# A transformer block in hyperbolic space on one core: banks of scores and products in one ring, first two groups interleaved

## Chip, cores and metric

One core of a Trainium2 chip. The metric is the device time of one execution in microseconds, lower is better.

## What is computed

x is 2 x 1024 tokens of 256 numbers; cond is 2 x 256. With D = 256, 16 heads of 16, and 1024 hidden numbers:

```python
def logmap0(x): n = _norm(x); return arctanh(clip(n, EPS, MAX)) * x / n
def expmap0(v): n = _norm(v); return tanh(n) * v / n
def plin(x, w, b): return expmap0(logmap0(x) @ w + b)
...
ada = t_emb @ w_ada + b_ada            # six vectors of D per batch
xn = layer_norm(logmap0(x)); xm = expmap0(xn * (1 + sc_msa) + sh_msa)
q, k, v = (_to_heads(plin(xm, w, b)) for w, b in ...)
attn = softmax(einsum('bhqd,bhkd->bhqk', logmap0(q), logmap0(k)) / sqrt(HD))
out_h = expmap0(attn @ logmap0(v))
attn_out = plin(_from_heads(out_h), w_o, b_o)
x = mobius_add(residual, expmap0(g_msa * logmap0(attn_out)))
xm = expmap0(layer_norm(logmap0(x)) * (1 + sc_mlp) + sh_mlp)
ff = plin(plin(xm, w_f1, b_f1), w_f2, b_f2)
return x_in + mobius_add(x, expmap0(g_mlp * logmap0(ff)))
```

Since logmap0 undoes expmap0 but for a clipped norm, the kernel works with plain vectors and a factor for each row. The two feed-forward weights have no nonlinearity between them but such a factor, so they are folded once: F = W1 W2 and G = W1 W1^T (which gives the norm of the hidden row).

## The kernel before

Five engine programs are written out by hand as lists of jobs: PE_AT, ACT_AT, DVE_ORDER, POOL_ORDER, SP_ORDER (lines 116 to 153). Each engine takes its jobs strictly in the order of its list, and semaphores join them. PE_AT and ACT_AT give what stands in the head (before the first exponential) and behind exponential n; in PE_AT, jobs ahead of a "|" stand before the sums of that place.

Head. ada.0 to ada.5 (L651) are the modulation. Tokens go in chunks of 256 (two tiles of 128; chunks 0 to 3 are batch 0, chunks 4 to 7 batch 1). For a chunk: u (VectorE, L891) normalises and modulates; u_first, u_rest or u_sq (ScalarE, L562 to L569) squares it, and GpSimd makes the clip from that (L446 to L453); uT (TensorE, L701) transposes u into a bank, which ScalarE (chunks 0 to 3, L570) or VectorE (L903) copies to uT in memory; za, zv and zb (L707 to L721) are the products with the weights of q, k and v; VectorE drains each with its bias (L906); split squares them on ScalarE (L582) and makes factors for each head on VectorE (L926); parts (L944) writes float16 high and low parts of q and k, after which SyncE transposes them by DMA into kT and qT, two instructions for a tile (L504, L505); on GpSimd or VectorE the values go to v1, whose 17th column holds ones. foldT (L661, transposes of W1), foldF (L671), foldP (L685) and foldB (L695) make F, G and the row for the bias, drained by ScalarE (L572 to L581).

Loop. Sixteen groups (batch, half of the queries, four heads), each with eight key tiles of 128. A key tile has two units (two heads each): TensorE makes their scores (L722 to L743, two matmuls in half the array each) in a slot of two banks, ScalarE takes the exponential of 1024 columns (L588 to L594) into a ring of three key tiles, and TensorE makes sums of the four heads (L744 to L757, four matmuls, a column quarter each) two key tiles later, in an accumulator bank, 0 or 1 by the group's parity. heads (VectorE, L979) transposes and divides a finished accumulator. Four groups make a half of a batch (a "layer unit" of 512 tokens); then y (product with W_o, L758), mid and x1 steps on VectorE and GpSimd, u2T (transposes, L767), ffG and ffF (products with G and F, L771), end steps, and the output is stored. These jobs stand between the exponentials of later groups. The last layer unit has the tail to itself.

PSUM has eight banks: two (wk_ps) are the accumulators, six (sc_ps) the three slots of scores. Slot of exponential n is n % 3. In the loop every product goes into the accumulator bank that the newest group doesn't use; take (L629) waits until that bank's last user was drained. w2w1 and b1_sb, which the folds read, lie in the ring of probabilities. So the first scores wait until the banks 2 to 7 are drained of all head jobs:

```python
bank = {"head": lambda: BANKS[kind](n), "loop": lambda: 1 - g % 2, "tail": lambda: TAIL_BANKS[kind] + n % 2}[state]()
...
if n >= BUFFERS:
    pe.wait_ge(probs_ready, n - BUFFERS + 1)
```

Of the kernel before, what the change touches and what calls it, by code (L numbers as in the profile page):

```python
# [1232 lines left out]
```

## Time and profile before

| | us |
|---|---|
| median of 2 runs | 436.85 (435.41 to 438.3) |
| the profiled execution | 436.14 |
| its span in the profile | 434.3 |
| first exponential starts | 72.84 |
| last exponential ends | 371.87 |
| TensorE, VectorE, ScalarE, GpSimd busy | 345.9, 317.7, 282.5, 70.4 |

The profile shows one execution. Busy time of an engine is the union of its instructions. A row of the timeline is a run of like instructions of one engine: start, duration, engine, line of the kernel, operation, tiles, and in brackets the idle time before it with the instruction that ended it. PEld is TensorE's weight load. Lines 1156 to 1164 are those of helpers that every step uses.

### The profile page before, as it was taken

How to read it: one execution, taken by the hardware profiler on the slowest of the kernel's cores; microseconds unless marked ns; L12 is line 12 of the kernel's file. 1: busy time of each engine (PE TensorE's matmuls, PEld its weight loads, DVE VectorE, ACT ScalarE, POOL GpSimd, SP SyncE). 2: the span in 40 equal slices, each digit the busy share in tenths (PEclk: the TensorE clock that was granted, in tenths of full speed). 3: DMA queues.
4: the chain of work that ended last, by engine and by line, in shares of the span. 5: the costliest groups of instructions: out<-in, count | busy, mean ns of one | idle time of the engine just before them, and what ended most of it. 6: DMA issues, size and time to landing. Idle time of an engine off the chain costs nothing.

```text
span 434.3 us, 6237 instructions
## 1 busy us (share of the span) xinstructions
PE 345.9 (80%) x2027; PEld 123.5 (28%) x2027; DVE 317.7 (73%) x1116; ACT 282.5 (65%) x395; POOL 70.4 (16%) x197
## 2 busy tenths in 40 slices
PE   0988996689989899898989999989999899710640
PEld 0344462113132332212422311431311251310530
DVE  3879989962947599798398749557658729669886
ACT  1051324798979768799579799949799948230130
POOL 1031101121010101311305041222130220400000
PEclk9999999999999999999999999999999999765595
DMA  8940554320060505000004200000100000000001
GB/s 280 387 142 2 97 97 90 64 42 2 1 98 0 98 0 100 1 2 0 2 0 63 84 2 2 0 2 1 50 0 2 2 2 0 14 37 0 0 1 48
DMA packets 38384, 19.67 MB, mean 45 GB/s; under 512 B 34512, under 2 KB 35792, under 8 KB 38224
## 3 DMA queue, kind: packets, MB, share of 16 engines
q1 hardware_dynamic: 37344, 16.78, 16.1%
q10 hardware_dynamic: 1008, 2.49, 1.8%
q8 instruction: 16, 0.26, 0.2%
q14 instruction: 16, 0.13, 0.1%
HBM read 8.79 MB, written 2.10 MB: 25 GB/s over the span
## 4 chain that ended last, share of the span: by engine, by line
DVE 34%; PE 30%; ACT 18%; issue 13%; DMA 3%; SPq 1%; POOL 0%; DVEq 0%; POOLq 0%
ACT probs L593 15%; PE wk_ps L639 12%; PE wk_ps L754 7%; PE sc_ps L639 6%; DVE small L1164 5%; PE sc_ps L740 4%; DVE proj L1164 3%; DVE small L1156 3%; DVE small L932 3%; DVE proj L1156 2%; DMA qT<-in_w_ada 2%; DVE parts L1156 2%; DVE qT L1164 2%; DVE lay L1164 2%; DVE parts L958 2%
## 5 line engine op out<-in xcount | busy, mean ns | idle before, releaser
L593 ACT ACTIVATE probs<-sc_ps 128x1024 f32<-128x1024 f32 x256 | 240.3, 1118 | 39.9 <-PE sc_ps L740 39.8
L754 PE MATMUL wk_ps<-probs,v 128*17 128x512 f32 x1024 | 135.6, 601 | 3.4 <-DVE proj L1164 1.3
L740 PE MATMUL sc_ps<-qT,kT 64*128 64x512 f16 x512 | 91.9, 386 | 18.5 <-DMA kT<-parts 4.5
L740 PEld LDWEIGHTS sc_ps<-qT,kT 64*128 64x128 f16 x512 | 21.7, 93 | 145.1 <-ACT probs L593 111.7
L1156 POOL TENSOR_TENSOR small<-small 128x4 f32<-128x4 f32 (+2 forms) x113 | 44.2, 400 | 72.0 <-DVE small L1156 49.0
L1160 POOL TENSOR_SCALAR small<-small 128x4 f32<-128x4 f32 (+3 forms) x40 | 10.7, 267 | 186.2 <-DVE small L787 73.4
L639 PE MATMUL wk_ps<-wqkv_sb,proj 128*128 128x256 f32 (+1 forms) x112 | 38.5, 484 | 1.8 <-ACT proj L558 1.5
L1164 DVE SCALAR_TENSOR_TENSOR small<-small 128x4 f32<-128x4 f32 (+3 forms) x156 | 30.0, 195 | 5.1
L1164 DVE SCALAR_TENSOR_TENSOR proj<-wk_ps,small,bqkv_sb 128x256 f32<-128x256 f32 (+1 forms) x28 | 15.7, 591 | 23.6 <-PE wk_ps L639 19.4
L754 PEld LDWEIGHTS wk_ps<-probs,v 128*17 128x17 f32 x1024 | 17.1, 95 | 42.0 <-issue 34.0
L639 PEld LDWEIGHTS wk_ps<-wqkv_sb,proj 128*128 128x128 f32 x112 | 20.0, 189 | 18.7 <-issue 11.8
L1156 DVE TENSOR_TENSOR small<-small 128x4 f32<-128x4 f32 (+2 forms) x125 | 20.7, 176 | 3.4
L639 PE MATMUL sc_ps<-qT,small 128*128 128x512 f32 x24 | 12.9, 695 | 12.4 <-DMA qT<-in_w_ada 11.8
L647 PE MATMUL sc_ps<-identf,lay 128*128 128x128 f32 x8 | 2.0, 428 | 23.7 <-DVE lay L1164 23.7
L552 ACT ACTIVATE lay<-qT 128x256 f32<-128x256 f32 x12 | 4.9, 406 | 22.4 <-DVE qT L1164 22.0
L985 DVE STREAM_TRANSPOSE attn<-wk_ps 128x512 f32<-128x512 f32 x16 | 11.4, 713 | 9.3 <-PE wk_ps L754 9.1
L639 PE MATMUL wk_ps<-fg,v 128*128 128x256 f32 x64 | 15.8, 390 | 2.0 <-DVE qT L1090 1.3
L552 ACT ACTIVATE qT<-lay 128x256 f32<-128x256 f32 x16 | 6.9, 533 | 13.6 <-DVE lay L1164 13.6
L1080 DVE CUSTOM_DVE_ANT_0 mods<-lay,wk_ps 128x256 f32<-128x256 f32 x12 | 5.0, 420 | 14.0 <-issue 7.1
L587 ACT ACTIVATE lay<-proj 128x768 f32<-128x768 f32 x8 | 6.4, 837 | 13.5 <-DVE proj L1164 13.5
L787 DVE CUSTOM_DVE_ANT_0 mods<-qT 128x256 f32<-128x256 f32 x36 | 14.3, 423 | 0.8
L1156 POOL TENSOR_TENSOR v<-proj,small 128x256 f32<-128x256 f32 x8 | 7.7, 977 | 43.4 <-DVE small L1164 43.4
(111 smaller groups left out, 429.0 us busy)
## 6 DMA issues: line engine op xcount, KB each, us to landing
out_x<-lay SPq DMA_DIRECT2D x4, 512.0 KB, 2.6
x_sb<-in_x SPq DMA_DIRECT2D x3, 512.0 KB, 17.8
qT<-in_w_ada SPq DMA_DIRECT2D x3, 512.0 KB, 12.1
attn<-in_w_f SPq DMA_DIRECT2D x1, 1024.0 KB, 16.8
probs<-in_w_f SPq DMA_DIRECT2D x1, 1024.0 KB, 19.2
...
```

Of the source, the lines that this page charges most:

```text
L552: return act.activation(junk, a, ACT.Square, accum_out=total)
L593: act.activation(probs[:, kt % RING, 2 * (n % 2):2 * (n % 2) + 2], sc_ps[:, n % BUFFERS], ACT.Exp, scale=1.0 / math.sqrt(HD)).then_inc(pro ...
L639: mm = pe.matmul(o, lhs(k), rhs(k), start=(k == 0), stop=(k == KD - 1))
L740: mm = pe.matmul(sc_ps[:, n % BUFFERS, j], kT[rows, b, 2 * hg + n % 2, P * kt:P * (kt + 1)], qT[rows, b, 2 * hg + n % 2, QW * qh:QW * (qh ...
L754: mm = pe.matmul(wk_ps[32 * j:32 * j + HD + 1, g % 2], v1[:, TB * b + kt, HG * hg + j], probs[:, n % RING, j], start=(kt == 0), stop=(kt = ...
L787: return dve.tensor_tensor_reduce(junk, a, a, 1.0, 0.0, ALU.mult, ALU.add, total)
L932: link(dve.tensor_reduce(ss[:, 3 * H * t:3 * H * (t + 1)], sqs[n][:, t].rearrange("p (h e) -> p h e", e=HD), AX_X, ALU.add))
L958: his.append(mark(dve.tensor_copy(parts[:, H * t:H * (t + 1), 0], z[:, t, D * s:D * (s + 1)].rearrange("p (h e) -> p h e", e=HD))))
L985: dve.transpose(by_query, wk_ps[:, n % 2]).then_inc(bank_free[n % 2], 1)
L1156: return self.eng.tensor_tensor(o, a, b, op)
L1160: return self.eng.tensor_scalar(o, a, s1, None, op1)
L1164: return self.eng.scalar_tensor_tensor(o, a, s, b, op1, op2)
```

## The change

1. The first two groups go through key tiles together: 0 to 3 of group 0, 0 to 3 of group 1, 4 and 5 of each, 6 and 7 of each. So both accumulators are open during the first 32 exponentials.
2. Which bank a job gets is planned (bank_plan). In the loop and the tail, the jobs listed in IN_SPARE use the accumulator bank that isn't open, where there is one; all others take a slot of two banks out of the ring of three, as a pair (uT with za, zv with zb, two of a kind otherwise), chosen by least recent use, and held until 3 exponentials later. An exponential's slot is planned in the same way (SLOT). The waits of TensorE name exactly the last users of the banks (BEFORE).
3. W2 and b1 have buffers of their own (w2_sb, b1_sb); the transposed W1 lies in the values of batch 1 (w1T). The values of chunk 4, the ones column of that half (now set by GpSimd before u_sq.4) and heads.0 wait for foldB.
4. foldF and foldP are done as two sets of 256 or fewer columns instead of 512.
5. The orders of all engines but SyncE are new: foldT.0 to foldT.3 stand ahead of ada.4 and uT.0, foldF.0 ahead of za.1, foldP.0 and foldF.1 ahead of za.2; zv.3 and zb.3 stand behind exponentials 2 and 5, and split.3 on ScalarE behind 5; chunks 4 to 7 and y.0, y.1 begin 5 to 20 exponentials later.

```diff
+def key_tile_order():
+
+
+    first = [(g, kt) for part in (range(0, 4), range(4, 6), range(6, KT)) for g in range(2) for kt in part]
+    return first + [(g, kt) for g in range(2, GROUPS) for kt in range(KT)]
+
+
+ORDER = key_tile_order()
...
 PE_AT = {
-    HEAD: "ada.0 ada.1 ada.2 ada.3 ada.4 foldT.0 uT.0 za.0 zv.0 zb.0 foldT.1 foldT.2 foldT.3 ada.5 uT.1 za.1"
-        " zv.1 zb.1 foldF.0 uT.2 foldP.0 za.2 zv.2 zb.2 uT.3 foldF.1 za.3 zv.3 foldB.0 zb.3",
-    22: "uT.4", 24: "za.4", 28: "zv.4 |", 30: "zb.4 |", 44: "uT.5 |", 46: "za.5 |", 48: "zv.5 |", 50: "zb.5 |",
-    64: "uT.6 | za.6", 66: "zv.6 | zb.6", 69: "y.0", 73: "y.1", 78: "uT.7", 80: "za.7", 83: "zv.7", 86: "zb.7 |",
-    109: "u2T.0", 110: "u2T.1", 112: "ffG.0 |", 113: "ffG.1", 114: "ffF.0", 116: "ffF.1 |", 136: "y.2", 138: "y.3",
-    173: "u2T.2", 174: "u2T.3", 176: "ffG.2 |", 177: "ffG.3", 178: "ffF.2 ffF.3", 198: "y.4", 202: "y.5 |",
-    236: "u2T.4 u2T.5", 238: "ffG.4 |", 239: "ffG.5", 240: "ffF.4", 242: "ffF.5 |",
+    HEAD: "ada.0 ada.1 ada.2 ada.3 foldT.0 foldT.1 foldT.2 foldT.3 ada.4 uT.0 za.0 zv.0 zb.0 ada.5 uT.1 foldF.0"
+        " za.1 zv.1 zb.1 uT.2 foldP.0 foldF.1 za.2 zv.2 zb.2 uT.3 foldB.0 za.3",
+    2: "zv.3", 5: "zb.3", 32: "uT.4", 34: "za.4", 36: "zv.4 |", 38: "zb.4 |", 52: "uT.5", 54: "za.5",
+    56: "zv.5 zb.5 |", 70: "y.0 uT.6 y.1", 74: "za.6 |", 77: "zv.6", 78: "zb.6 |", 96: "uT.7", 100: "za.7",
+    102: "zv.7 zb.7", 106: "u2T.0 u2T.1", 108: "ffG.0", 110: "ffG.1 |", 114: "ffF.0", 116: "ffF.1 |", 135: "y.2",
+    139: "y.3", 174: "u2T.2", 177: "u2T.3 ffG.2 ffG.3", 180: "ffF.2 ffF.3 |", 197: "y.4", 201: "y.5",
...
 ACT_AT = {
-    HEAD: "u_first.0 uT.0 u_rest.0 foldT.0 split.0 foldT.1 foldT.2 foldT.3 uT.1 split.1 foldF.0 uT.2 foldP.0"
-        " uT.3 split.2 foldF.1 foldB.0 split.3",
-    23: "u_sq.4", 30: "split.4", 44: "u_sq.5", 50: "split.5", 61: "u_sq.6", 66: "split.6", 77: "u_sq.7",
-    85: "split.7", 86: "mid_tanh.0", 110: "u2_sq.0", 130: "end_tanh.0", 150: "mid_tanh.1", 175: "u2_sq.4",
-    193: "end_tanh.1", 213: "mid_tanh.2", 235: "u2_sq.8",
+    HEAD: "foldT.0 foldT.1 foldT.2 foldT.3 u_first.0 uT.0 u_rest.0 split.0 uT.1 foldF.0 split.1 foldP.0 uT.2"
+        " foldF.1 uT.3 split.2 foldB.0",
+    5: "split.3", 33: "u_sq.4", 38: "split.4", 52: "u_sq.5", 56: "split.5", 70: "u_sq.6", 78: "split.6",
...
+    " split.3 parts.3 x_stats.1 x_norm.1 u.4 heads.0 uT.4 za.4 heads.1 zv.4 zb.4 split.4 parts.4 u.5"
+    " heads.2 uT.5 za.5 zv.5 zb.5 split.5 parts.5 heads.3 u.6 uT.6 y.0 y.1 gy.0 mid_sq.0 mid_sq.1 za.6"
+    " mid_sq.2 zv.6 mid_sq.3 zb.6 split.6 parts.6 heads.4 u.7 x1.0 uT.7 x1_norm.0 za.7 zv.7 zb.7 u2.0"
+    " u2T.0 u2T.1 heads.5 ffG.0 split.7 ffG.1 heads.6 ffF.0 ffF.1 end_y.0 end_sq.0 end_sq.1 end_sq.2"
+    " end_sq.3 heads.7 parts.7 end_tanh.0 y.2 y.3 gy.1 mid_sq.4 mid_sq.5 mid_sq.6 mid_sq.7 heads.8 x1.1"
+    " x1_norm.1 heads.9 u2.1 u2T.2 u2T.3 ffG.2 ffG.3 heads.10 ffF.2 ffF.3 end_y.1 end_sq.4 end_sq.5"
...
+HOLD = 3
+IN_SPARE = frozenset(words(
+    "ada.4 ffF.2 ffF.5 ffG.1 ffG.3 ffG.5 ffG.7 foldB.0 foldP.0 u2T.2 u2T.3 u2T.7 uT.0 uT.1 uT.3 uT.4 uT.5"
+    " uT.6 uT.7 y.2 y.4 za.0 za.1 za.3 za.4 za.5 za.6 zb.0 zb.1 zb.2 zb.4 zb.5 zb.6 zv.0 zv.1"))
+
+
+def bank_plan():
+
+
+    use, before, slot_of = {}, {}, {}
+    freed, filled, user = [0] * 8, [0] * 8, [[] for _ in range(8)]
+    used, holder, until = [0] * BUFFERS, [None] * BUFFERS, [0] * BUFFERS
+    exps, count, newest, open_ = 0, 0, 0, [False] * 2
+
+    def pick():
+        able = [i for i in range(BUFFERS) if holder[i] is None]
+        return min(able, key=lambda i: used[i]) if able else min(range(BUFFERS), key=lambda i: until[i])
+
     for kind, n in JOBS["pe"]:
-        if (kind, n) == ("exp", 0):
-            state, before = "loop", list(freed)
-        if kind == "sums" and ORDER[n][1] == 0:
-            g = ORDER[n][0]
-            at["sums", g] = (g % 2, freed[g % 2], None)
-            freed[g % 2] += 1
-        if kind in BANKS:
-            bank = {"head": lambda: BANKS[kind](n), "loop": lambda: 1 - g % 2, "tail": lambda: TAIL_BANKS[kind] + n % 2
-                    }[state]()
-            at[kind, n] = (bank, freed[bank], filled[bank])
+        count += 1
+        if kind == "exp":
+            exps = n + 1
+            for i in range(BUFFERS):
+                if holder[i] is not None and until[i] <= n:
+                    holder[i] = None
+            i = pick()
+            holder[i], used[i], slot_of[n] = None, count, i
+            two = (SCORES + 2 * i, SCORES + 2 * i + 1)
+            before[kind, n] = sorted({job for bank in two for job in user[bank]})
+            for bank in two:
+                user[bank] = [("exp", n)]
+        elif kind == "sums":
+            g, kt = ORDER[n]
+            bank = g % 2
+            if kt == 0:
+                use[kind, g], before[kind, g], user[bank] = (bank, freed[bank], None), user[bank], [(kind, g)]
+                freed[bank] += 1
+                newest = g
+            open_[bank] = kt < KT - 1
+        elif kind in BANKS:
+            if exps == 0:
+                bank = BANKS[kind](n)
+            elif (kind, n) in IN_SPARE and not open_[1 - newest % 2]:
+                bank = 1 - newest % 2
+            else:
+                name, member = PAIRS.get(kind, (kind, None))
+                pair = (name, n if member is not None else n // 2)
+                member = n % 2 if member is None else member
+                if pair not in holder:
+                    i = pick()
+                    holder[i] = pair
+                i = holder.index(pair)
+                until[i], used[i] = exps + HOLD, count
+                bank = SCORES + 2 * i + member
+            use[kind, n], before[kind, n], user[bank] = (bank, freed[bank], filled[bank]), user[bank], [(kind, n)]
             freed[bank] += 1
             filled[bank] += 1
-        if (kind, n) == ("sums", UNITS // KTU - 1):
-            state = "tail"
-    return at, before
-
-
-BANK_USE, HEAD_USES = uses_of_banks()
+    return use, before, slot_of
+
+
+BANK_USE, BEFORE, SLOT = bank_plan()
...
-        w2w1 = pr[:, 0:4096].rearrange("p (f n) -> p f n", f=KF)
-        b1_sb = pr[:, 4096:4096 + FF]
+        w1T = v1[:, TB:].rearrange("p t h e -> p (t h e)")[:, 0:KF * D].rearrange("p (f n) -> p f n", f=KF)
...
+                if kind == "u_sq" and n == TB // CH:
+                    drained(pool, "foldB", 0)
+                    pool.memset(v1[:, TB:, :, HD:HD + 1], 1.0).then_inc(consts, 1)
...
-                bank, use, _ = BANK_USE[key, n]
-                if use:
-                    pe.wait_ge(bank_free[bank], use)
-                return banks[bank], bank_full[bank]
+                for kind, i in BEFORE[key, n]:
+                    if kind == "exp":
+                        pe.wait_ge(probs_ready, i + 1)
+                    else:
+                        drained(pe, kind, i)
+                if key == "exp":
+                    return None
+                return banks[BANK_USE[key, n][0]], bank_full[BANK_USE[key, n][0]]
...
-                    for part in (slice(0, 2 * D),) if n == 0 else (slice(0, D), slice(D + P, 2 * D)):
+                        for i in range(KF // 2):
+                            drained(pe, "foldT", i)
+
+                    for o, rhs in ((bank[:, 0:D], w2_sb), (bank[:, D + P * n:2 * D], w1T[:, :, P * n:D])):
                         for f in range(KF):
-                            mm = pe.matmul(bank[:, part], w2w1[:, f, D + P * n:D + P * (n + 1)], w2w1[:, f, part],
+                            mm = pe.matmul(o, w1T[:, f, P * n:P * (n + 1)], rhs[:, f],
                                            start=(f == 0), stop=(f == KF - 1))
...
-                    if n >= BUFFERS:
-                        pe.wait_ge(probs_ready, n - BUFFERS + 1)
+                    take("exp", n)
                     for j in range(2):
                         rows = slice(64 * j, 64 * (j + 1))
-                        mm = pe.matmul(sc_ps[:, n % BUFFERS, j], kT[rows, b, 2 * hg + n % 2, P * kt:P * (kt + 1)],
+                        mm = pe.matmul(sc_ps[:, SLOT[n], j], kT[rows, b, 2 * hg + n % 2, P * kt:P * (kt + 1)],
```

## Rows read from the trace of the kernel before

**Rows 1.** The page: busy time of each engine, and the chain that ended last

```profile
PE 345.9 (80%) x2027; PEld 123.5 (28%) x2027; DVE 317.7 (73%) x1116; ACT 282.5 (65%) x395; POOL 70.4 (16%) x197
...
DVE 34%; PE 30%; ACT 18%; issue 13%; DMA 3%; SPq 1%; POOL 0%; DVEq 0%; POOLq 0%
```

**Rows 2.** Busy time of each engine (x instructions) by stage, clock, DMA, GB/s

```profile
core 0: us, PE busy (x) PEld busy (x) DVE busy (x) ACT busy (x) POOL busy (x), PEclk, DMA share, GB/s
72.84:98.54 25.70, 19.92 (x140) 3.77 (x136) 20.96 (x82) 22.43 (x25) 4.93 (x8) 0.93 0.36 68
98.54:371.87 273.33, 252.96 (x1638) 75.87 (x1634) 189.56 (x638) 230.58 (x287) 52.75 (x158) 1.00 0.11 20
371.87:434.30 62.43, 18.90 (x64) 14.25 (x64) 48.50 (x215) 10.85 (x48) 2.15 (x10) 0.63 0.04 17
```

**Rows 3.** Waits: who waited for whom, us in total, times, longest

```profile
ACT probs L593 <- PE sc_ps L740: 39.8, 32, 5.1
```

**Rows 4.** Timeline of ScalarE and TensorE in the loop

```profile
324.23 20.39 ACT L593 ACTIVATE probs<-sc_ps 128x1024 f32<-128x1024 f32 x22
344.11 0.81 ACT L552 ACTIVATE qT<-lay 128x256 f32<-128x256 f32 x1
...
291.03 0.60 PE L740 MATMUL sc_ps<-qT,kT 64*128 64x512 f16 x4
292.55 0.60 PE L740 MATMUL sc_ps<-qT,kT 64*128 64x512 f16 x4
...
126.29 0.61 PE L740 MATMUL sc_ps<-qT,kT 64*128 64x512 f16 x4
126.83 1.99 PE L639 MATMUL wk_ps<-wqkv_sb,proj 128*128 128x256 f32 x8
129.74 0.60 PE L740 MATMUL sc_ps<-qT,kT 64*128 64x512 f16 x4
```

**Rows 5.** DMA issue of W1, and timeline of the head and first exponentials

```profile
attn<-in_w_f SPq DMA_DIRECT2D x1, 1024.0 KB, 16.8
...
4.59 0.48 SPq L491 DMA_DIRECT2D attn<-in_w_f  x1
...
20.42 0.42 ACT L552 ACTIVATE lay<-kT 128x256 f32<-128x256 f32 x1 [14.43 <-DVE kT L1164]
...
26.39 0.75 DVE L1164 SCALAR_TENSOR_TENSOR proj<-wk_ps,small,bqkv_sb 128x512 f32<-128x512 f32 x1 [0.86 <-issue]
...
30.66 1.09 PE L669 MATMUL sc_ps<-identf,attn 128*128 128x128 f32 x8 [0.92 <-DVE proj L1164]
32.71 0.60 ACT L558 ACTIVATE probs<-sc_ps 128x512 f32<-128x512 f32 x1 [0.26 <-PE sc_ps L669]
...
41.73 7.03 PE L679 MATMUL sc_ps<-probs 128*128 128x512 f32 x16
...
59.36 1.94 DVE L932 TENSOR_REDUCE small<-lay 128x48 f32<-128x768 f32 x2 [1.52 <-ACT lay L587]
59.80 1.33 SPq L505 DMA_TRANSPOSE qT<-parts  x1
...
72.84 4.69 ACT L593 ACTIVATE probs<-sc_ps 128x1024 f32<-128x1024 f32 x5
...
82.60 1.23 SPq L504 DMA_TRANSPOSE kT<-parts  x1
...
85.99 0.39 PE L740 MATMUL sc_ps<-qT,kT 64*128 64x512 f16 x2 [3.50 <-DMA kT<-parts]
```

**Rows 6.** The bursts of products: TensorE, ScalarE, and busy time by stage

```profile
287.20 1.97 PE L639 MATMUL wk_ps<-fg,v 128*128 128x256 f32 x8 [0.93 <-DVE qT L1090]
...
289.53 11.20 ACT L593 ACTIVATE probs<-sc_ps 128x1024 f32<-128x1024 f32 x12 [5.10 <-PE sc_ps L740]
...
110.00:184.00 74.00, 68.60 (x422) 20.74 (x414) 56.97 (x158) 59.52 (x76) 7.07 (x16) 1.00 0.26 44
184.00:204.00 20.00, 17.55 (x125) 3.54 (x125) 18.03 (x75) 20.00 (x23) 3.97 (x16) 1.00 0.00 1
204.00:222.00 18.00, 16.15 (x98) 7.61 (x96) 9.39 (x30) 10.24 (x19) 4.24 (x12) 1.00 0.01 1
...
278.00:290.00 12.00, 10.73 (x56) 6.05 (x55) 3.21 (x11) 5.29 (x13) 4.24 (x12) 1.00 0.00 0
...
344.00:360.00 16.00, 14.39 (x88) 7.57 (x88) 5.79 (x19) 9.01 (x17) 4.24 (x12) 1.00 0.01 2
```

More of the change, by code:

```diff
@@ L206 @@
                "end_tanh")
-def uses_of_banks():
-    at, freed, filled, state, g, before = {}, [0] * 8, [0] * 8, "head", 0, None
-    for kind, n in JOBS["pe"]:
-        if (kind, n) == ("exp", 0):
-            state, before = "loop", list(freed)
-        if kind == "sums" and ORDER[n][1] == 0:
-            g = ORDER[n][0]
-            at["sums", g] = (g % 2, freed[g % 2], None)
-            freed[g % 2] += 1
-        if kind in BANKS:
-            bank = {"head": lambda: BANKS[kind](n), "loop": lambda: 1 - g % 2, "tail": lambda: TAIL_BANKS[kind] + n % 2
-                    }[state]()
-            at[kind, n] = (bank, freed[bank], filled[bank])
+PAIRS = {"uT": ("uT", 0), "za": ("uT", 1), "zv": ("zv", 0), "zb": ("zv", 1), "foldF": ("foldF", None),
+         "foldP": ("foldP", 0), "foldB": ("foldP", 1)}
@@ L327, in build @@
         st1 = cols(2 * UT).rearrange("p (t s) -> p t s", s=2)
-        wk_ps = ctx.enter_context(nc.psum_tensor("wk_ps", [P, 2, 512], F32))
+        acc_ps = ctx.enter_context(nc.psum_tensor("acc_ps", [P, 2, QW], F32))
         sc_ps = ctx.enter_context(nc.psum_tensor("sc_ps", [P, BUFFERS, 2, QW], F32))
-        banks = [wk_ps[:, 0], wk_ps[:, 1]] + [sc_ps[:, i, j] for i in range(BUFFERS) for j in range(2)]
+        banks = [acc_ps[:, 0], acc_ps[:, 1]] + [sc_ps[:, i, j] for i in range(BUFFERS) for j in range(2)]
         ld_x = [sem(f"ld_x{i}") for i in range(4)]
@@ L572, in _ @@
                 elif kind == "foldT":
[L573 removed]
+                    copy(w1T[:, 2 * n:2 * n + 2].rearrange("p f n -> p (f n)"), kind, n)
                 elif kind == "foldF":
@@ L689, in _ @@
                     pe.wait_ge(ld_b1c, 16)
-                    for f in range(KF):
-                        j = f % 4
-                        mm = pe.matmul(bank[32 * j:32 * (j + 1)], b1c_sb[:, f:f + 1].to_broadcast([P, 32]), w2w1[:, f],
-                                       start=(f < 4), stop=(f >= 4), tile_position=(0, 32 * j))
+                    for i, rhs in enumerate((w2_sb, w1T)):
+                        for f in range(KF):
+                            j = f % 4
+                            mm = pe.matmul(bank[32 * j:32 * (j + 1), D * i:D * (i + 1)],
+                                           b1c_sb[:, f:f + 1].to_broadcast([P, 32]), rhs[:, f],
+                                           start=(f < 4), stop=(f >= 4), tile_position=(0, 32 * j))
                     mm.then_inc(filled, 1)
@@ L725, in _ @@
                     b, qh, hg = group(g)
-                    if n == 0:
-                        for i in range(SCORES, 8):
-                            pe.wait_ge(bank_free[i], HEAD_USES[i])
                     if n % KTU == 0 and hg == 0:
@@ L750, in _ @@
                         take("sums", g)
+                    if g == GROUPS // 2 and kt == 0:
+                        pe.wait_ge(consts, 4)
                     if g in (0, GROUPS // 2) and kt % CH == 0:
@@ L772, in _ @@
                     if n == 0:
-                        drained(pe, "foldB", 0)
+                        for i in range(2):
+                            drained(pe, "foldF", i)
                     drained(pe, "u2T", n)
@@ L972, in _ @@
                     if n >= TB // CH:
+                        if n == TB // CH:
+                            drained(dve, "foldB", 0)
                         values = [tt(v1[:, CH * n + t, :, 0:HD],
```

24 lines of the change are left out of this document (13 added, 11 removed), and 21 rows, old and new, of tables (DVE_ORDER, PE_AT, POOL_ORDER).

## Prediction

> **What bounds the kernel now.** I read the page first (the engines' shares and the chain that ended last), then the busy time by stage, then the waits, then the timelines of ScalarE and TensorE side by side. No engine is full over the span: TensorE 80%, VectorE 73%, ScalarE 65%, and the chain changes hands between VectorE, TensorE and ScalarE [rows 1]. So it has to be read by stage. There are three: a head up to the first exponential at 72.84 us, a loop of 256 exponentials up to 371.87 us, and a tail of 62.4 us in which VectorE is busy 48.5 us [rows 2]. The two stretches of the loop in rows 2 split it after 24 exponentials; in the second, of 273.3 us, ScalarE is busy 230.6 us and idle 42.7 [rows 2]. It waits 39.8 us for scores, in 32 pieces [rows 3]. The reader is to see in the timelines that two paces alternate. Where TensorE has nothing else to do, 22 exponentials take 344.11 - 324.23 = 19.88 us, 0.904 each, so ScalarE needs 1.81 us for a key tile (two exponentials) [rows 4]. Where TensorE has to catch up, it starts a new pair of scores every 1.52 us (291.03, 292.55) [rows 4]; that is its own need for a key tile, 0.29 less than ScalarE's. With one product of a projection in between, two pairs of scores start 129.74 - 126.29 = 3.45 us apart [rows 4], so a product costs TensorE 1.93 us. TensorE gains only 0.29 us per key tile on ScalarE, so each product pushes up to 1.93 - 0.29 = 1.64 us of idle time into ScalarE. Some 30 products and 10 groups of transposes (0.6 us) stand in the loop. TensorE's need there is then 128 x 1.52 + 30 x 1.93 + 10 x 0.6 = 258 us, ScalarE's 128 x 1.81 = 232 us plus about 21 us of its other work (273.3 us less 232 exponentials at 0.904, less 42.7 us of idle). Both are well under 299: the loop is bound by TensorE in bursts and by ScalarE between them, and could become shorter by some 40 us at most.
>
> **The change, part by part.** The sum is made against the profiled execution (434.3 us of span and 1.84 around it, 436.14); the median of the runs shown is 0.7 above that, and a measurement of this kernel tells about 2% (8.7 us) from no change.
>
> *Folds put first.* The four transposes of the first folding (foldT) now stand ahead of ada.4 and uT.0 on TensorE and ahead of the squares u_first.0 on ScalarE. The weights that they read land at 4.59 + 16.8 = 21.4 us, and the four took 30.66 to 33.31 = 2.65 us with their copies [rows 5]. So ScalarE is free at about 24.0 us instead of 20.42, when it began the squares [rows 5]. Behind it wait the clip on GpSimd, the copy of uT.0 and za.0. The copy then ends at about 25.7 and za.0 at 27.8 us, where VectorE took it at 26.39 [rows 5]; +1.5 us for all that follows on VectorE, which is the bound of the head (between 0 and +3.6).
>
> *Folds split and moved.* foldF.0 as two 256-wide sets costs what the 512-wide one does (7.03 us [rows 5]; I take 0, at most 1). It moves ahead of za.1, which VectorE doesn't want before 44.4: hidden. foldP.0 and foldF.1 (together about 7.5 us) now stand ahead of za.2, so zb.2 ends near 60 us while VectorE wants it at 58.8, and the copy of uT.3 still precedes the squares of split.2 as it did when VectorE waited 1.52 us for them [rows 5]: I take +1.2 more, 2.7 together for the third chunk. The memory of folded weights and the later fill of the ones column cost nothing: GpSimd idles most of that time.
>
> *Softmax starts earlier.* The first two groups are interleaved, so sixteen exponentials need only key tiles 0 to 3 (eight did before). The last of these transposes is issued at 59.80 + 1.33 = 61.1 us; a transposition lands 2.2 us after its issue ends (82.60 + 1.23 against the scores at 85.99) [rows 5]. With the slip of 1.5 that is 64.8 us, and za.3, the last product that stays ahead of them, is done by then. First exponential at about 65.2 instead of 72.84 us. After exponential 5 ScalarE meets split.3, whose input VectorE gives only after parts.2, at about 74.7 us: exponential 6 starts near 75.6. Then 18 more take 16.3 us: 24 are done at 92 us, and key tile 7, due at 91.3, doesn't stop them. Before, the 24 took until 98.54 [rows 2], with a wait of 3.50 us on TensorE for a transposed tile [rows 5]. Gain 6 us (9.5 if split.3 comes in time, 2 if the chunks slip by another 4).
>
> *Waits on one spare bank gone.* In the loop every product went through the one idle accumulator bank, and the next had to wait until VectorE had drained it: ffF.3 starts at 287.20 after an idle 0.93 us and ScalarE idles 5.10 us in one piece [rows 6]. TensorE isn't busy for 1.85, 1.27 and 1.61 us of the three bursts of the second half-layer and for 5.4 of 110 to 184 us, of which about 3.8 stand before products [rows 6]. Together 8.5 us. With products in slots of the score ring these go. I take -8.5; the ends are 0 (if the wait only moves to the slot) and -20 (if freely placed products also let ScalarE work through half of its waits of [rows 3]).
>
> *The ring loses a slot.* 23 of the loop's products and transposes are not on the list for the spare bank, in 17 holds of a slot. No row shows a ring of two slots. Two slots still sustain ScalarE's pace: scores of 0.39 us and sums of about 1 us fit into the 1.81. But TensorE can't run ahead, so a hold costs from nothing to one exponential, 17 x 0.904 = 15.4 us. Most of the idle time per product is there already (1.64 of 1.93 is not covered by running ahead), so I take a sixth, +2.5.
>
> *parts.7 behind heads.7.* The last key tiles of batch 1 now wait for the end of group 7 (exponential 130) and are needed at 140 and 142. heads.7 and parts.7 take some 7 us on VectorE, the transposition 3.4 [rows 5], the ten exponentials 9 and two products between them 3: 0 to +3, I take +1. Tail: same work, same dependences, 0 (within 1); its products only have other banks.
>
> Sum: 436.14 - 6 - 8.5 + 2.5 + 1 = 425.1, with the 0.7 up to the median 425.8.
>
> A rule speaks against the change. TensorE's wait for a drained bank before ffF.3 is only 0.93 us [rows 6]. The Trainium skill (TensorE: Matmul & The Clock Gate, section "HAM oscillation — how this bites in real kernels") reports that in a matmul kernel whose loops had been reordered to keep TensorE fed, a second PSUM buffer gave no further gain. By it the two terms on banks would be nothing, and the sum would be the second rival below.
>
> **The rivals.**
> *Better than that: placement pays too.* TensorE's 258 us need and an earlier start leave room. If half of ScalarE's 39.8 us [rows 3] go as well as the head's 6, and the ring costs little: 436.85 - 6 - 20 = 411. For it: products no longer wait in one file, and a due time can be met. Against: the bursts still have three or four products within a few key tiles, and 1.64 each is arithmetic, not a wait.
> *The loop gains nothing.* TensorE was busy 16.15 of 18 us and 14.39 of 16 in the bursts [rows 6], so the banks were hardly the limit, and what they gave back goes to the ring. Only the start remains: 436.85 - 6 = 431.
> *Slower: the slots come back late.* VectorE drains products in its own fixed order, behind work of other steps; it is busy 18.0 us of 20 from 184 to 204 us [rows 6]. If it comes to a product later than three exponentials (2.7 us) after its end, the score that needs the slot waits in TensorE's queue and everything behind it does, sums included. Then the 8.5 us are not gained, only moved, and all 17 holds cost a full exponential: 436.85 - 6 + 15.4 = 446. For it: za waits for a clip on GpSimd, y and ffG for norms. Against: those steps keep the spare bank more than the slots.
>
> **How the numbers follow.** Forecast 0.45 (own range 418 to 431), placement pays too 0.15, the loop gains nothing 0.28, slots late 0.12. The range reaches from 411 to 440: below it is part of the first rival, above it most of the last, with about 2 in 10 outside. Faster by over 2% is below 428.1: most of the forecast (0.38), the first rival (0.15) and a little of the second: 0.54. Slower by over 2% is above 445.6: 0.08. Within 2%: 0.38.
>
> **What would show it.** The first exponential at 63 to 67 us and a gap on ScalarE before split.3; the end of exponential 24 near 92 us; ScalarE's wait for scores down from 39.8 to about 30 us; no single wait over 3 us in the bursts of ffG and ffF; the last exponential over near 361 us; a tail of 62 us. It is wrong if the first exponential comes after 69 us (the folds cost more), if weight loads of the scores wait longer for VectorE than before (slots late), or if the loop from the first to the last exponential still takes some 299 us or more.

## The result, and the profile after

The changed kernel takes 418.19 us (median of 11 runs, 415.61 to 419.42) against 435.74 us (10 runs) for the kernel before, run beside it: a ratio of 0.9586, interval 0.9558 to 0.9613. That is 17.5 us less, where 11 were forecast. Times are medians; one of the four runs of late_orders_before, told below, lay 1.6% above the fastest of that kernel, and its ratio and interval leave it out. The profiled execution has a span of 415.3 us. The page's busy times, and the stages cut where rows 2 cut them (first exponential, 24 of them done, last one over, end; counted by the mean step, the cuts lie up to 0.3 us early):

```profile
PE 341.6 (82%) x2059; PEld 127.6 (31%) x2059; DVE 316.9 (76%) x1116; ACT 281.9 (68%) x395; POOL 69.2 (17%) x198
```

```profile
68.00:93.83 25.83, 23.73 (x150) 6.40 (x146) 24.11 (x83) 23.64 (x26) 4.30 (x4) 0.94 0.46 79
93.83:354.85 261.02, 250.47 (x1638) 77.41 (x1638) 194.27 (x659) 230.23 (x287) 55.37 (x165) 1.00 0.11 22
354.85:415.30 60.45, 16.72 (x64) 12.69 (x64) 48.49 (x215) 10.99 (x48) 2.15 (x10) 0.67 0.04 18
```

Beside [rows 2]: the second stretch went from 273.3 to 261.0 us. TensorE is busy 2.5 us less in it (252.96 to 250.47), and not busy for 10.6 us where it was 20.4 (273.33 - 252.96). So of 12.3 us, 9.8 are idle time of TensorE that went. ScalarE's wait for scores, 39.8 before [rows 3], is now

```profile
ACT probs L640 <- PE sc_ps L791: 32.1, 26, 5.0
```

The head, in the timelines of the changed kernel (start, duration, engine, line, and in brackets the idle time before and its releaser; L640 is the exponential, L634 the squares of split, L791 scores, L690 products):

```profile
23.24 1.09 ACT L605 ACTIVATE v<-sc_ps 128x512 f32<-128x512 f32 x2 [17.32 <-PE sc_ps L720]
24.58 1.08 ACT L605 ACTIVATE v<-sc_ps 128x512 f32<-128x512 f32 x2 [0.26 <-PE sc_ps L720]
25.56 0.41 ACT L599 ACTIVATE lay<-kT 128x256 f32<-128x256 f32 x1
...
30.02 0.75 DVE L1222 SCALAR_TENSOR_TENSOR proj<-acc_ps,small,bqkv_sb 128x512 f32<-128x512 f32 x1 [5.08 <-PE acc_ps L690]
...
59.98 1.23 SPq L548 DMA_TRANSPOSE kT<-parts  x1
...
64.01 1.33 SPq L549 DMA_TRANSPOSE qT<-parts  x1
...
67.57 1.18 PE L791 MATMUL sc_ps<-qT,kT 64*128 64x512 f16 x6 [2.68 <-DMA qT<-parts]
...
68.00 2.85 ACT L640 ACTIVATE probs<-sc_ps 128x1024 f32<-128x1024 f32 x3 [3.20 <-PE sc_ps L791]
...
69.07 3.08 PE L690 MATMUL sc_ps<-wqkv_sb,proj 128*128 128x256 f32 x8 [0.32 <-ACT probs L640]
...
72.52 2.85 ACT L640 ACTIVATE probs<-sc_ps 128x1024 f32<-128x1024 f32 x3 [1.67 <-PE sc_ps L791]
75.54 0.84 ACT L634 ACTIVATE lay<-proj 128x768 f32<-128x768 f32 x1 [0.17 <-DVE proj L1222]
76.73 0.84 ACT L634 ACTIVATE lay<-proj 128x768 f32<-128x768 f32 x1 [0.35 <-DVE proj L1222]
77.48 24.90 ACT L640 ACTIVATE probs<-sc_ps 128x1024 f32<-128x1024 f32 x27
```

The reader is to see that the four copies of foldT now stand ahead of the squares (25.56 where [rows 5] has 20.42), that za.0 reaches VectorE at 30.02 instead of 26.39, that everything of chunk 1 slips by as much (its last transposition is issued at 64.01, 59.80 before), and that the first exponential is nevertheless 4.8 us earlier, with 27 of them in one piece after split.3. Between exponentials 2 and 3 ScalarE waits 1.67 us. There TensorE makes zv.3, which takes 3.08 us (row of 69.07); the granted clock from 67.9 to 71.3 us is 0.50, the lower of its two levels, 1.2 and 2.4 GHz. Ahead of the first scores TensorE had waited 2.68 us for the transposed tiles.

Where the time went is best seen from the start of every exponential. Counted off in ScalarE's timelines (within a run of like rows by its mean step), in us, with the experiments told below:

| start of exponential | 0 | 12 | 24 | 32 | 48 | 64 | 96 | 128 | 160 | 208 | 240 | 255 |
|---|---|---|---|---|---|---|---|---|---|---|---|---|
| before | 72.8 | 86.4 | 99.3 | 110.5 | 127.6 | 147.5 | 192.0 | 231.0 | 263.2 | 318.7 | 352.7 | 370.8 |
| changed | 68.0 | 82.9 | 93.9 | 101.1 | 121.2 | 141.0 | 178.4 | 218.8 | 250.5 | 303.7 | 335.2 | 353.9 |
| before_plan | 72.4 | 86.1 | 101.2 | 112.8 | 130.0 | 149.8 | 195.4 | 234.1 | 266.2 | 320.4 | 357.0 | 374.6 |
| no_interleave | 67.3 | 90.8 | 103.9 | 111.2 | 130.7 | 150.4 | 187.8 | 228.2 | 259.9 | 313.2 | 344.6 | 363.3 |
| late_orders_before | 67.3 | 82.2 | 93.1 | 100.4 | 120.4 | 140.2 | 177.7 | 218.0 | 250.2 | 304.3 | 340.7 | 358.3 |
| places_before | 67.8 | 84.5 | 95.4 | 102.7 | 133.8 | 153.6 | 199.2 | 237.9 | 270.0 | 324.2 | 360.7 | 378.3 |

The lead of the changed kernel is 5.4 us at exponential 24, 12.2 at 128 and 16.9 at the last; the tail adds 2.0. Most of what is gained behind 24 comes between 64 and 96 (44.5 us before, 37.4 now). TensorE's waits of over 0.15 us in the second stretch say what went: 9.5 us ended by VectorE before, 0.6 now, and 2.2 us ended by an exponential before, 1.3 now.

A burst of the changed kernel, TensorE (L690 are products, L698 transposes, L791 scores; the sums between them are left out), and ScalarE's longest wait:

```profile
331.89 1.99 PE L690 MATMUL sc_ps<-fg,v 128*128 128x256 f32 x8
333.82 0.61 PE L791 MATMUL sc_ps<-qT,kT 64*128 64x512 f16 x4
334.36 1.99 PE L690 MATMUL acc_ps<-fg,v 128*128 128x256 f32 x8
336.19 1.89 PE L690 MATMUL sc_ps<-fg,v 128*128 128x256 f32 x8
337.92 1.89 PE L690 MATMUL acc_ps<-fg,v 128*128 128x256 f32 x8
340.72 0.60 PE L791 MATMUL sc_ps<-qT,kT 64*128 64x512 f16 x4
```

```profile
341.15 13.86 ACT L640 ACTIVATE probs<-sc_ps 128x1024 f32<-128x1024 f32 x15 [4.96 <-PE sc_ps L791]
```

Three products follow each other in different banks (sc_ps, acc_ps) with no wait, and the next scores stand at once behind them. ScalarE still idles 4.96 us here: the burst is work, not waiting.

### The profile page after: what moved, and what is told of

Same layout as the page of the kernel before. It is cut to its first block, busy times and chain, and to the rows that moved or that the text cites. A ratio compares the mean times of both kernels' runs of the same rounds, so it can differ in the third digit from the quotient of the medians.

```text
span 415.3 us, 6325 instructions
## 1 busy us (share of the span) xinstructions
PE 341.6 (82%) x2059; PEld 127.6 (31%) x2059; DVE 316.9 (76%) x1116; ACT 281.9 (68%) x395; POOL 69.2 (17%) x198
## 4 chain that ended last, share of the span: by engine, by line
PE 42%; ACT 21%; DVE 20%; issue 12%; DMA 3%; SPq 1%; POOL 1%; DVEq 0%; POOLq 0%
ACT probs L640 18%; PE sc_ps L690 15%; PE acc_ps L807 9%; PE acc_ps L690 8%; PE sc_ps L791 7%; DVE small L1222 3%; DVE small L1214 2%; DMA qT<-in_w_ada 2%; PE sc_ps L732 2%; DVE proj L1222 1%; DVE qT L1222 1%; DVE proj L1214 1%; DVE lay L1222 1%; PE acc_ps L698 1%; DVE parts L1214 1%
## 5 line engine op out<-in xcount | busy, mean ns | idle before, releaser
L640 ACT ACTIVATE probs<-sc_ps 128x1024 f32<-128x1024 f32 x256 | 239.3, 1124 | 32.4 <-PE sc_ps L791 32.1
L807 PE MATMUL acc_ps<-probs,v 128*17 128x512 f32 x1024 | 134.7, 598 | 0.9 <-ACT probs L640 0.8
L791 PE MATMUL sc_ps<-qT,kT 64*128 64x512 f16 x512 | 91.9, 386 | 13.5 <-ACT probs L640 2.8
L791 PEld LDWEIGHTS sc_ps<-qT,kT 64*128 64x128 f16 x512 | 22.7, 93 | 140.6 <-ACT probs L640 112.7
L1218 POOL TENSOR_SCALAR small<-small 128x4 f32<-128x4 f32 (+3 forms) x40 | 10.2, 256 | 177.8 <-DVE small L841 66.3
L807 PEld LDWEIGHTS acc_ps<-probs,v 128*17 128x17 f32 x1024 | 17.0, 95 | 38.5 <-issue 31.1
L690 PE MATMUL acc_ps<-wqkv_sb,proj 128*128 128x512 f32 (+1 forms) x64 | 24.7, 523 | 0.8 <-ACT proj L605 0.8
L690 PE MATMUL sc_ps<-qT,small 128*128 128x512 f32 x24 | 13.8, 728 | 11.9 <-DMA qT<-in_w_ada 11.0
L698 PE MATMUL sc_ps<-identf,lay 128*128 128x128 f32 x20 | 3.3, 310 | 23.7 <-DVE lay L1222 23.7
L690 PE MATMUL sc_ps<-wqkv_sb,proj 128*128 128x256 f32 (+1 forms) x64 | 22.4, 490 | 0.3 <-ACT probs L640 0.3
L1222 DVE SCALAR_TENSOR_TENSOR proj<-acc_ps,small,bqkv_sb 128x512 f32<-128x512 f32 (+1 forms) x16 | 9.9, 646 | 15.4 <-PE acc_ps L690 12.3
L1043 DVE STREAM_TRANSPOSE attn<-acc_ps 128x512 f32<-128x512 f32 x16 | 11.4, 712 | 12.8 <-PE acc_ps L807 12.4
L690 PE MATMUL sc_ps<-wo_sb,attn 128*128 128x256 f32 x48 | 13.0, 423 | 2.4 <-DVE attn L1056 2.3
L690 PEld LDWEIGHTS sc_ps<-wqkv_sb,proj 128*128 128x128 f32 x64 | 12.4, 202 | 8.3 <-issue 5.0
L690 PEld LDWEIGHTS acc_ps<-wqkv_sb,proj 128*128 128x128 f32 x64 | 11.5, 189 | 11.1 <-issue 8.2
```

Source lines behind the costliest of these rows:

```text
L640: act.activation(probs[:, kt % RING, 2 * (n % 2):2 * (n % 2) + 2], sc_ps[:, SLOT[n]], ACT.Exp, scale=1.0 / math.sqrt(HD)).then_inc(probs_r ...
L690: mm = pe.matmul(o, lhs(k), rhs(k), start=(k == 0), stop=(k == KD - 1))
L698: mm = pe.transpose(bank[:, P * i:P * (i + 1)], tile[:, P * k:P * (k + 1)], identf[:])
L791: mm = pe.matmul(sc_ps[:, SLOT[n], j], kT[rows, b, 2 * hg + n % 2, P * kt:P * (kt + 1)], qT[rows, b, 2 * hg + n % 2, QW * qh:QW * (qh + 1) ...
L807: mm = pe.matmul(acc_ps[32 * j:32 * j + HD + 1, g % 2], v1[:, TB * b + kt, HG * hg + j], probs[:, n % RING, j], start=(kt == 0), stop=(kt ...
L1043: dve.transpose(by_query, acc_ps[:, n % 2]).then_inc(bank_free[n % 2], 1)
```

## The experiments

**before_plan**: the kernel before, with bank_plan, take and SLOT of the change, all orders kept.

```diff
-BANK_USE, HEAD_USES = uses_of_banks()
+BANK_USE, BEFORE, SLOT = bank_plan()
...
-                    if n >= BUFFERS:
-                        pe.wait_ge(probs_ready, n - BUFFERS + 1)
+                    take("exp", n)
```

> The kernel before, orders of all engines unchanged; only the banks of the loop and the tail are planned as in the change (list for the spare bank, all else in slots of the score ring). If the banks bring what the prediction took for them (-8.5 + 2.5), it takes 427 to 431 us and ScalarE waits some 6 us less for scores than 39.8. If the gain of the loop comes from where the jobs stand (rival), it stays within 2 us of 435.7. If slots come back late, over 440.

437.48 us beside 435.19, ratio 1.0054 (1.0023 to 1.0085). The banks alone bring nothing; the kernel is some 2 us slower. (The list IN_SPARE is the one made for the new orders; a list of its own for the old ones wasn't tried.) Its stage from exponential 24 on:

```profile
101.20:375.70 274.50, 253.27 (x1634) 77.26 (x1632) 189.38 (x638) 229.75 (x284) 52.76 (x158) 0.99 0.11 20
```

TensorE is not busy for 21.2 us (274.50 - 253.27), no less than before. The waits for a drained bank gave way to waits for a slot: of its waits, 3.6 us are ended by VectorE (9.5 before) and 9.3 by an exponential (2.2 before). ffG.0 now stands behind an exponential, in a slot of sc_ps:

```profile
PE sc_ps L780 <- ACT probs L633: 5.1, 10, 1.5
PE sc_ps L683 <- ACT probs L633: 4.2, 6, 1.8
...
211.86 1.97 PE L683 MATMUL sc_ps<-fg,lay 128*128 128x256 f32 x8 [1.81 <-ACT probs L633]
```

Part of the 2 us can be the clock's: by exponential 24, where this kernel is already 1.9 us behind, it was at its lower level for two stretches of 6.8 us (73.3 to 80.1 and 86.9 to 93.7 us), in the kernel before for one of 3.4 us (74.1 to 77.5).

**no_interleave**: the changed kernel with the first two groups one after the other.

```diff
-    return first + [(g, kt) for g in range(2, GROUPS) for kt in range(KT)]
+    return [(g, kt) for g in range(GROUPS) for kt in range(KT)]
```

> The changed kernel with the first two groups one after the other again. The first exponential stays at 68.0 us. Exponential 12 then needs key tile 6, which lands at about 90.5 us, where the changed kernel is at exponential 20: if the interleaving is what turns the early start into time, 8 exponentials of 0.91 are lost, 424 to 427 us. If TensorE's work in the rest of the loop sets the end anyway (rival), ScalarE makes it up between the products and it takes 418 to 421.

426.92 us, ratio 0.9806 (0.9773 to 0.9839): 8.7 us over the changed kernel, as the first theory has it. ScalarE's timeline shows the whole of it in one row:

```profile
77.18 5.75 ACT L639 ACTIVATE probs<-sc_ps 128x1024 f32<-128x1024 f32 x6
90.78 1.02 ACT L639 ACTIVATE probs<-sc_ps 128x1024 f32<-128x1024 f32 x1 [7.85 <-PE sc_ps L790]
93.16 1.94 ACT L639 ACTIVATE probs<-sc_ps 128x1024 f32<-128x1024 f32 x2 [1.36 <-PE sc_ps L790]
```

The first exponential is at 67.34, but twelve later ScalarE waits 7.85 us for key tile 6. Without the interleaving the earlier start is worth nothing: exponential 24 comes 4.6 us later than in the kernel before. Nor is the loss made up: it is 10.0 us at exponential 24 and 9.4 at the last.

**all_slots**: the changed kernel, no job of the loop in the spare accumulator bank.

```diff
-            elif (kind, n) in IN_SPARE and not open_[1 - newest % 2]:
+            elif exps == UNITS and (kind, n) in IN_SPARE and not open_[1 - newest % 2]:
```

> The changed kernel, but no job of the loop uses the spare accumulator bank: all take slots of the ring (head and tail unchanged). If a hold costs ScalarE little (a sixth of an exponential, as predicted), 418 to 421 us. If each of the further holds costs a whole exponential of 0.904 (rival), some 10 to 13 more holds make 427 to 430 us, with longer waits of ScalarE for scores.

442.22 us, ratio 1.0164 (1.0138 to 1.019): 24 us over the changed kernel, and more than the second theory's dearest. 19 more jobs are in slots. ScalarE's wait for scores, the stage from exponential 24 on, TensorE's waits in it (L791 scores, L690 products), and two rows of TensorE in which scores stand behind VectorE:

```profile
ACT probs L640 <- PE sc_ps L791: 56.5, 33, 8.2
...
94.20:380.46 286.26, 258.56 (x1638) 81.41 (x1638) 194.50 (x659) 231.16 (x287) 55.43 (x165) 0.98 0.10 20
...
PE sc_ps L791 <- ACT probs L640: 6.6, 13, 1.1
PE sc_ps L690 <- ACT probs L640: 4.9, 6, 1.2
PE sc_ps L791 <- DVE qT L1222: 4.7, 2, 2.5
PE sc_ps L791 <- DVE small L1138: 2.3, 1, 2.3
...
209.91 0.61 PE L791 MATMUL sc_ps<-qT,kT 64*128 64x512 f16 x2 [2.33 <-DVE small L1138]
...
241.74 0.39 PE L791 MATMUL sc_ps<-qT,kT 64*128 64x512 f16 x2 [2.52 <-DVE qT L1222]
```

The two rows are the slots-late mechanism: scores wait until VectorE has drained a product, and everything on TensorE waits behind them. It is real, but a part only. The stage is 25.2 us longer than the changed kernel's. TensorE is not busy for 27.7 us instead of 10.6; its waits ended by VectorE are 7.2 us (0.6 in the changed kernel) and those ended by an exponential 11.5 (1.3). The other 8.1 us are longer busy time (258.56 against 250.47): the granted clock was 0.50 from 209.6 to 213.0, from 288.1 to 294.9 and from 318.8 to 322.2 us, where in the changed kernel it stayed at 1.00 from 71.3 to 358.0. That the total comes near the 446 that was put on late slots is therefore no proof of that sum.

**ring2**: the kernel before with two slots.

```diff
-                    if n >= BUFFERS:
-                        pe.wait_ge(probs_ready, n - BUFFERS + 1)
+                    if n >= 2:
+                        pe.wait_ge(probs_ready, n - 1)
...
-                        mm = pe.matmul(sc_ps[:, n % BUFFERS, j], kT[rows, b, 2 * hg + n % 2, P * kt:P * (kt + 1)],
+                        mm = pe.matmul(sc_ps[:, n % 2, j], kT[rows, b, 2 * hg + n % 2, P * kt:P * (kt + 1)],
```

> The kernel before with two slots for the scores instead of three (exponential n uses slot n % 2), all else as it was. As predicted, two slots sustain ScalarE's pace: undisturbed stretches stay at 0.90 to 0.93 us per exponential, and only the idle time at products grows, by up to the 0.3 to 0.5 us of each of 30 products that running ahead hid: 445 to 451 us. If two slots can't sustain it (rival), the pace itself goes to 1.0 us or more and the time to 460 or more.

447.31 us, ratio 1.0262 (1.0233 to 1.0292), inside the expectation. Undisturbed, 24 exponentials take 22.43 us:

```profile
263.43 22.43 ACT L593 ACTIVATE probs<-sc_ps 128x1024 f32<-128x1024 f32 x24
...
298.99 1.94 ACT L593 ACTIVATE probs<-sc_ps 128x1024 f32<-128x1024 f32 x2 [5.10 <-PE sc_ps L740]
```

0.93 us each against 0.90 [rows 4]: two slots nearly sustain the pace. ScalarE's wait for scores is 48.0 us where it was 39.8 [rows 3], so 8 of the 11 us (447.31 against 436.46 beside it) are longer waits. A third slot, kept free of products all the way, is worth these 11 us.

**late_orders_before** and **places_before**: the changed kernel with the places of before, first from y.2 on, then from chunk 5 on.

```diff
-    139: "y.3", 174: "u2T.2", 177: "u2T.3 ffG.2 ffG.3", 180: "ffF.2 ffF.3 |", 197: "y.4", 201: "y.5",
-    236: "u2T.4 u2T.5", 238: "ffG.4", 240: "ffG.5 ffF.4 ffF.5 |",
+    173: "u2T.2", 174: "u2T.3", 176: "ffG.2 |", 177: "ffG.3", 178: "ffF.2 ffF.3", 198: "y.4", 202: "y.5 |",
+    236: "u2T.4 u2T.5", 238: "ffG.4 |", 239: "ffG.5", 240: "ffF.4", 242: "ffF.5 |",
...
-    52: "uT.5", 54: "za.5", 56: "zv.5 zb.5 |", 70: "y.0 uT.6 y.1", 74: "za.6 |", 77: "zv.6", 78: "zb.6 |",
+    44: "uT.5 |", 46: "za.5 |", 48: "zv.5 |", 50: "zb.5 |", 64: "uT.6 | za.6", 66: "zv.6 | zb.6", 69: "y.0",
```

> The changed kernel with the orders of before from y.2 on (behind exponential 130) on TensorE, ScalarE and VectorE; bank plan and everything earlier unchanged. If the places of the jobs make the gain there (135 us from exponential 128 to the last instead of 140), it costs 3 to 6 us: 421 to 424. If the banks make it (rival), it stays at 418 to 419.

422.75 us (422.37 without its slowest run), ratio 0.9662 (0.9595 to 0.9728), 4 to 5 us over the changed kernel; the intervals of the two ratios overlap a little, so the size rests on the table. There it starts 0.7 us ahead, is 0.6 behind at exponential 208 and 5.5 at 240, in the middle of the burst from ffG.4 to ffF.5, and 4.4 at the last. So the old places cost 5.1 us, 3.8 of it in that burst (between exponentials 232 and 244). In it ffG.4 alone took 3.44 us (1.99 in the changed kernel), at a granted clock of 0.50 from 333.3 to 336.7 us:

```profile
333.68 3.44 PE L690 MATMUL sc_ps<-fg,v 128*128 128x256 f32 x8 [0.61 <-ACT probs L640]
```

> The changed kernel with the places of before for everything from chunk 5 on, on TensorE, ScalarE, VectorE and GpSimd (chunk 4 stays at exponentials 32 to 38); head, interleaving, buffers and bank plan are the change's. The late orders alone cost 4.6 us. From exponential 64 to 128 the changed kernel gained 5.7 us on the one before, and the plan in the orders of before gained nothing there: if the places make that too, 427 to 430 us. If the gain of 64 to 128 comes with the interleaving and the banks (rival), it stays at 422 to 424.

442.29 us, ratio 1.0105 (1.0063 to 1.0147). Both theories missed: it is 1% slower than the kernel before. One row tells why:

```profile
125.76 1.09 PE L697 MATMUL acc_ps<-identf,proj 128*128 128x128 f32 x4 [7.87 <-DVE proj L1221]
```

uT.5 (the transposes of chunk 5) stands only 6 exponentials behind zb.4, and TensorE waits 7.87 us in it for VectorE, which is still in chunk 4. The granted clock is then 0.50 from 122.6 to 129.4 us. From exponential 36 to 48 this kernel loses 11 us on the changed one. The interleaving moves chunk 4 back by ten exponentials, so chunk 5 has to move too. Behind that stall the places can be read by themselves, as far as the stall leaves no arrears: from exponential 48 to the last it takes 244.5 us, the kernel before 243.2, before_plan 244.6 and the changed kernel 232.7. Of the 11.8 us, 6.5 lie between exponentials 64 and 128 (84.3 against 77.8) and 5.3 behind, as in late_orders_before.

**head_order_before, fold_late, parts7_first**: the changed kernel with parts of the head, or one job on VectorE, in the order of before. The edit on TensorE of head_order_before; fold_late moves foldT alone:

```diff
-    HEAD: "ada.0 ada.1 ada.2 ada.3 foldT.0 foldT.1 foldT.2 foldT.3 ada.4 uT.0 za.0 zv.0 zb.0 ada.5 uT.1 foldF.0"
-        " za.1 zv.1 zb.1 uT.2 foldP.0 foldF.1 za.2 zv.2 zb.2 uT.3 foldB.0 za.3",
+    HEAD: "ada.0 ada.1 ada.2 ada.3 ada.4 foldT.0 uT.0 za.0 zv.0 zb.0 foldT.1 foldT.2 foldT.3 ada.5 uT.1 za.1"
+        " zv.1 zb.1 foldF.0 uT.2 foldP.0 za.2 zv.2 zb.2 uT.3 foldF.1 za.3 foldB.0",
```

> The changed kernel with foldT.0 behind ada.4, foldT.1 to 3 behind zb.0 on TensorE, and on ScalarE behind the squares u_first and u_rest, as before. If these four transposes and copies are what put za.0 on VectorE from 26.39 to 30.02 us, it comes back to 26.4 to 27.5, the first exponential to 64.5 to 66, and the time to 415 to 416 us. If foldF.0 then waits for foldT.3 and pushes za.1 (rival), the first exponential stays at 67 to 68 and the time at 418.

416.5 us, ratio 0.956 (0.9524 to 0.9596): not told apart from the changed kernel. za.0 is back at 26.77 us, but the first exponential is at 67.39, as the rival has it. The step is not quite the rival's: foldF.0 doesn't end later (43.1 us; 43.6 in the changed kernel). It still stands ahead of za.1, and VectorE, which now comes to za.1 3 us sooner, waits for it:

```profile
44.82 0.75 DVE L1222 SCALAR_TENSOR_TENSOR proj<-acc_ps,small,bqkv_sb 128x512 f32<-128x512 f32 x1 [1.53 <-PE acc_ps L690]
...
59.43 1.23 SPq L548 DMA_TRANSPOSE kT<-parts  x1
```

The first transposition of chunk 1 is issued at 59.43 us, hardly sooner than 59.98. So foldF.0 ahead of za.1 delays chunk 1 nearly as much by itself as foldT first does; the two don't add.

> The changed kernel with TensorE's and ScalarE's head in the order of before (foldT late, foldF.0 behind zb.1, foldF.1 behind uT.3; za.3 ahead of foldB.0), the rest unchanged. If the folds put first are what delays parts.1 from 55.8 to 60.0 us, it comes back to 56, the transposed tiles of chunk 1 to 63.3, and the first exponential to 65 to 66 (foldF.1, 5.5 us, is then still ahead of za.3); key tiles 4 to 7 come 4 us sooner. Time 415 to 417. If the start isn't what the rest of the loop waits for (rival), 418.

415.29 us, ratio 0.952 (0.9489 to 0.9551). Its head (ScalarE, TensorE's zv.3, SyncE):

```profile
55.97 1.23 SPq L548 DMA_TRANSPOSE kT<-parts  x1
...
66.82 2.85 ACT L640 ACTIVATE probs<-sc_ps 128x1024 f32<-128x1024 f32 x3
...
67.89 1.99 PE L690 MATMUL sc_ps<-wqkv_sb,proj 128*128 128x256 f32 x8 [0.47 <-ACT probs L640]
...
70.25 2.85 ACT L640 ACTIVATE probs<-sc_ps 128x1024 f32<-128x1024 f32 x3 [0.58 <-PE sc_ps L791]
...
75.22 20.32 ACT L640 ACTIVATE probs<-sc_ps 128x1024 f32<-128x1024 f32 x22
```

Its parts.1 is back at 56 us as expected (55.97; 59.98 in the changed kernel). The first exponential at 66.82 misses the 65 to 66 of the expectation: TensorE, not the tiles, holds it now (foldF.1, za.3 and foldB.0 end at 66.3). What counts is further on: exponential 6 starts 2.3 us sooner than in the changed kernel, and every later one in the table's places 2.2 to 2.3 us too. 1.2 of it is the start. The other 1.1 is zv.3, which takes 1.99 us instead of 3.08: TensorE waited 0.20 us within the first scores instead of 2.68 ahead of them, and its granted clock stayed at 1.00.

> The changed kernel itself, beside head_order_again on one chip: 417 to 419 us.

> The kernel of head_order_before once more, beside the changed kernel. If its 415.3 against 418.2 is real, it is 2 to 3.5 us below changed_again, as its exponentials 24 to 240 all come 2.3 us sooner; if it was the difference of two chips (rival), within 1 us.

Both on one chip: 417.61 us (ratio 0.9573, 0.9547 to 0.96) and 415.21 us (0.9516, 0.9482 to 0.9551). The difference of 2.4 us is within what was expected, but the two intervals just touch. In the two pairs of profiled executions the last exponential starts 2.2 us sooner (351.6 against 353.8) and 3.0 (350.9 against 353.9), so a gain is likely real: the version with the old order of the head is the best of all that were run, about half a per cent below the changed kernel. How much of it belongs to the order and how much to the clock stays open: three of its six runs have a mean granted clock of 0.955 and take 413.22 to 414.16 us, the other three 416.25 to 417.72, and of the changed kernel's six (416.62 to 419.71) none is above 0.948.

> The changed kernel with parts.7 ahead of heads.7 on VectorE, as before. If parts.7 behind heads.7 costs what was predicted, 1 us (416.5 to 417.5). If the two products at exponentials 135 and 139 cover it (rival), no change from 418.2.

416.8 us, ratio 0.9568 (0.9517 to 0.9619): no difference from the changed kernel that these times can show. The traces settle it: from exponential 96 to the last it takes 175.4 us (180.4 to 355.8), the changed kernel 175.5. What parts.7 costs behind heads.7 is nothing, within 0.1 us.

## Why the prediction was right, and where it wasn't

*What bounds the kernel.* Right: two paces, with TensorE's bursts in between, and a tail that is VectorE's (busy 48.5 of 60.5 us). TensorE's need per product holds, and falls a little: the product at 336.19 is followed by the next after 1.73 us, where an isolated one costs 1.93. The Trainium skill (TensorEngine Tiling (Array Packing), section "Key Properties") says that a change of tiling mode drains TensorE; products, scores and sums use three modes, and these rows agree with it: a product takes 0.1 to 0.2 us less where no change lies between it and the next. No run here measures the change of mode by itself.

*Folds put first.* The mechanism held, the size didn't: +1.5 us was taken, 3.6 was the upper end and came (30.02 - 26.39). W1 landed later (issue to landing 18.0 us instead of 16.8), and VectorE then waited 5.08 us for za.0 itself. Together with the slip of the third chunk it was 4.3 us (parts.2 at 74.09 instead of 69.78), forecast 2.7. A second price was put at nothing: foldF.0 ahead of za.1 was to be hidden. It was, but only because foldT had already made VectorE late; fold_late, which takes foldT back, leaves chunk 1 at 59.43. Only head_order_before, which takes both back, has it at 55.97.

*Softmax starts earlier.* First exponential at 68.0 (65.2 forecast, 2.8 late by the slip above; the 2.2 us from issue to scores held: 64.01 + 1.33 against 67.57). The stretch between exponentials 5 and 6, squares included, was worked out as 5 us (70.6 to 75.6) and came to 2.1 (75.37 to 77.48), as the start was late and so had less to wait for; 1.67 us behind exponential 2 weren't foreseen. Exponential 24 starts 5.4 us sooner than before, -6 forecast. That the two are so close is partly luck: a start too late and a gap too short nearly cancel. That the interleaving is needed for it, and not the early start alone, no_interleave shows.

*Waits on one spare bank gone, -8.5.* This is the step that failed. The idle time of TensorE did fall by about what was written (9.8 us, 8.9 of it waits that VectorE ended), but not by the banks alone: before_plan has the banks and the old places and gains nothing. The step took placement for a rival of small weight. Places of before from chunk 5 on cost 11.8 us from exponential 48 to the last (244.5 against 232.7). In the old places the waits only moved: the jobs then wait for an exponential to free a slot (9.3 us) instead. The other way round, the new orders as they stand can't run with every product in the spare bank. TensorE has y.0 ahead of uT.6, so uT.6 would wait until y.0 is drained, and VectorE drains uT.6 first; za.7 would wait for heads.5, which stands behind it on VectorE. Each is a circle. This is read from the lists; no run has the new places without the slots, with such pairs turned round. So the slots allow these orders, the time comes with the orders, and how much of the 11.8 us other orders could bring without the slots stays open. The rule of the Trainium skill that the prediction set against the change, that the banks would bring nothing, holds for the banks alone here (437.48 against 435.19 us), and not for the change.

*The ring loses a slot, +2.5.* Its bounds were 0 to 15.4. ring2 puts 11 us on a ring that is always two deep, and all_slots 24 us on 19 more jobs in slots, over a microsecond each, slower clock included. What the 23 jobs of the change cost isn't measured by itself. TensorE's waits in the changed loop are 2.0 us in all (0.6 for VectorE, 1.3 for exponentials), so they can't hold it up much; what ScalarE loses since TensorE runs ahead less is not in that number. That the list keeps a job in a slot where VectorE comes to it soon is its purpose and isn't shown by a run of its own. The slower rival was a real mechanism, seen in all_slots and not in the change.

*parts.7 and the tail.* +1 was nothing (parts7_first). The tail was forecast at 0 and gave 2.0 us, of which the last section tells.

*The signs.* The first exponential (68.0) missed its 63 to 67 and stayed under the 69 that would have refuted the forecast; ScalarE's wait fell to 32.1 (about 30 forecast); the loop ended at 355 us (361). One sign failed outright: no single wait over 3 us in the bursts was to be left, and one of 4.96 is.

Sum: forecast 425.8, measured 418.2; 417.1 to 425.1 for the profiled run. Of the 8.0 us between, the loop from exponential 24 on is 6.6 (-11.6 instead of -8.5 + 2.5 + 1), the tail 2.0, and the start -0.6. The number lies in the stated range, but the loop's share was right in sign for a reason that the runs don't bear out. The first rival, that placement pays too, has the mechanism; its 411 took 20 us for it, where the loop gave 11.6, and 418.2 lies about midway between it and the forecast.
